# Row normalisation and weight folding of the cross-attention in one stage, with weights laid out turned and packed on the host

## The chip, the cores and the metric

The kernel runs on one core of a Trainium2 chip. The metric is the device time of one execution in microseconds (us), lower is better. Three runs of the kernel before gave 2005.3, 2008.43 and 2009.88 us, a median of 2008.43 us. Engines are named as the profile names them: PE is TensorE (PEld its weight loads), DVE VectorE, ACT ScalarE, POOL GpSimd, SP SyncE, which here only issues DMAs.

## The reference, cut to what matters

The program is one layer: cross-attention of 16 x 64 rows of `x` (width 256) over 1601 context rows per sequence, then a delta-rule layer, then a quantised feed-forward layer. The change touches only what stands ahead of the scores of the cross-attention.

```python
x = x + _L0_xattn_ref(_layernorm(x, axis=-1), ctx_512, Wq, w_kc_q, w_kc_kv, W_qr, W_kr, Wo)

# inside, H=16 heads, K=128, D_C=64, D_CQ=192, R=64
q_hk = (hidden_q @ Wq.T).reshape(b, s, H, K)
q_big = jnp.einsum('bshk,hkq->bshq', q_hk, w_kc_q)
q_r = jnp.einsum('bshq,hqr->bhsr', q_big, W_qr)
k_r = jnp.einsum('bld,hdr->bhlr', kv_rope, W_kr)
scores = jnp.einsum('bhsr,bhlr->bhsl', q_r, k_r)
ctx_lat = jnp.einsum('bhsd,hkd->bshk', ctx_c, w_kc_kv)
out = ctx_lat.reshape(b, s, H * K) @ Wo.T
```

Every step from `hidden_q` to the scores is linear, so both kernels multiply the weights of a head together first: one 256 x 64 map from the normalised row to the query that is compared with the context (Wq, w_kc_q, W_qr, W_kr folded), and one 64 x 256 map from the attended context to the output (w_kc_kv, Wo folded).

## The kernel before

The program is a chain of stages. Each opens its own SBUF tiles, PSUM banks and semaphores, holds a `nc.Block()` with one instruction list per engine, and ends with a barrier over all engines and a clearing of its semaphores. Nothing of a stage starts before the stage ahead of it has ended on every engine.

Three stages stand ahead of the attention:

- `load_phase` (line 92): one DMA of `x` into `resid` (1 MB, line 100), and the identity matrix on POOL.
- `norm_phase` (line 115) with the tag `n1_`: on DVE the row sums (150), the centring (152), the sums of squares (154) and the scaling (169), each over all 8 tiles of 128 rows at once; on ACT the squares (184) and the roots (186); on PE 16 transposes (204); then ACT copies the turned rows to `x_hi` (195) and DVE computes the rest `x_lo` (174). The pair hi and lo carries f32 accuracy through PE's faster one-pass type.
- `fold_phase` (line 211): a loop over 8 pairs of heads. SP loads a pair by 10 DMAs (lines 267 to 276), two pairs ahead at the start, later each set only when the queries of the pair that used the buffer are done (the wait on `q_done`, line 283). PE turns the weights by 14 transposes (`turn`, 289 to 310), ACT and DVE copy them out of PSUM (362, 365, 392). Then `maps` (312): the rope map (318), the output map (325), the latent map (332), the query map (341), with copies by ACT (369, 372, 375) and DVE (398, 400, 403) between them. Then `queries` (344): for each half of the 1024 rows 6 matmuls of 512 columns (351), two ACT copies (383), two DVE subtractions (414). Each engine runs `maps(n)`, `turn(n+1)`, `queries(n)` in this order, so pairs don't overlap except for `turn`.

The pairs are run by hardware loops (`Fori`), and because a loop's waits need positive values every semaphore is first raised by one in a small block of its own (`start_at_one`). `attention_phase` (429) follows; its first instructions are memsets on POOL (572) and DVE (844). It, and all that comes behind it, is not changed.

Of the kernel before, what the change touches and what calls it, by code (L numbers as in the profile page):

```python
# [86 lines left out]

def load_phase(nc, x, resid, ident):
    with ExitStack() as ctx:
        m = Pools(nc, ctx)
        x_loaded, ident_zero, ident_ready = m.sem("x_loaded"), m.sem("ident_zero"), m.sem("ident_ready")
        block = ctx.enter_context(nc.Block())

        @block.sync
        def _(sp):
            sp.dma_start(resid[:], x.rearrange("b t d -> (b t) d").rearrange("(n p) d -> p n d", p=P)).then_inc(x_loaded, 16)  # L100
            sp.wait_ge(x_loaded, 16)

        @block.gpsimd
        def _(pool):
            nc.gpsimd.memset(ident[:], 0.0).then_inc(ident_zero, 1)
            pool.wait_ge(ident_zero, 1)
            nc.gpsimd.affine_select(out=ident[:], in_=ident[:], compare_op=ALU.not_equal, fill=1.0, base=0,
                                    pattern=[[-1, P]], channel_multiplier=1).then_inc(ident_ready, 1)
            pool.wait_ge(ident_ready, 1)
# [101 lines left out]
def fold_phase(nc, w, ident, hi, lo, q_split, out_map):  # L211

    PAIRS = XH // 2
    HC = XQ // 2
    with ExitStack() as ctx:
        m = Pools(nc, ctx)  # L220
        wq = m.sb("f_wq", [P, 2, 2, D])
        kcq = m.sb("f_kcq", [P, 2, 2, XQ])
        kckv = m.sb("f_kckv", [P, 2, 2, XC])
        wqr = m.sb("f_wqr", [HC, 2, 4, XR])
        wkr = m.sb("f_wkr", [XC, 2, 2, XR])
        wo = m.sb("f_wo", [P, 2, DCH, 2 * XK])
        ropeT = m.sb("f_ropeT", [XR, 4 * HC + 2 * XC])
        kcqT = m.sb("f_kcqT", [HC, 2, 2, XK])
        woT = m.sb("f_woT", [P, 2, D])
        rope_map = m.sb("f_rope_map", [HC, 2, 2, XC])  # L230
        lat_map = m.sb("f_lat_map", [P, 2, XC])
        map_hi, map_lo = m.sb("f_map_hi", [P, DCH, P], F32R), m.sb("f_map_lo", [P, DCH, P], F32R)
        ps_rope, ps_kcq, ps_wo = m.ps("f_ps_rope", [P, 512]), m.ps("f_ps_kcq", [P, 512]), m.ps("f_ps_wo", [P, 512])
        ps_small, ps_map, ps_out = m.ps("f_ps_small", [P, 512]), m.ps("f_ps_map", [P, 512]), m.ps("f_ps_out", [P, 512])
        ps_q = m.ps("f_ps_q", [P, 2, 512])
        loaded = [m.sem(f"f_loaded{p}") for p in range(2)]
        passed, sp_passed = m.sem("f_passed"), m.sem("f_sp_passed")
        turned, rope_copied, kcq_copied, wo_copied = (m.sem("f_" + s) for s in ("turned", "rope_copied", "kcq_copied", "wo_copied"))
        rope_map_done, rope_map_copied, lat_done, lat_copied = (m.sem("f_" + s) for s in ("rope_map_done", "rope_map_copied", "lat_done", "lat_copied"))
        map_done, map_hi_copied, map_copied = (m.sem("f_" + s) for s in ("map_done", "map_hi_copied", "map_copied"))  # L240
        out_done, out_hi_copied, out_copied = (m.sem("f_" + s) for s in ("out_done", "out_hi_copied", "out_copied"))
        q_done, q_hi_copied, q_copied = (m.sem("f_" + s) for s in ("q_done", "q_hi_copied", "q_copied"))
        out_zeroed = m.sem("f_out_zeroed")
        start_at_one(nc, m.semaphores)
        block = ctx.enter_context(nc.Block())
        LOADS = 10

        def over_pairs(eng, prologue, maps, turn, queries):

            def step(i, more):  # L250
                for p in range(2):
                    n = i * 2 + p
                    maps(n, p)
                    if more or p == 0:
                        turn(n + 1, i + p, 1 - p)
                    queries(n, p)

            prologue()
            with eng.Fori(0, PAIRS // 2 - 1) as i:
                step(i, True)  # L260
            step(PAIRS // 2 - 1, False)

        @block.sync
        def _(sp):
            def load(n, p):
                rows = w["Wq"][bass.ds(n * 2 * XK, 2 * XK), :].rearrange("(h k) d -> k h d", k=XK)
                sp.dma_start(wq[:, p], rows).then_inc(loaded[p], 16)
                sp.dma_start(kcq[:, p], w["w_kc_q"][bass.ds(n * 2, 2)].rearrange("h k c -> k h c")).then_inc(loaded[p], 16)
                sp.dma_start(kckv[:, p], w["w_kc_kv"][bass.ds(n * 2, 2)].rearrange("h k c -> k h c")).then_inc(loaded[p], 16)
                for c in range(2):  # L270
                    for h in range(2):
                        part = w["W_qr"][bass.ds(n * 2 + h, 1), c * HC:(c + 1) * HC, :].rearrange("h c r -> (h c) r")
                        sp.dma_start(wqr[:, p, 2 * h + c, :], part).then_inc(loaded[p], 16)
                sp.dma_start(wkr[:, p], w["W_kr"][bass.ds(n * 2, 2)].rearrange("h c r -> c h r")).then_inc(loaded[p], 16)
                for c in range(DCH):
                    sp.dma_start(wo[:, p, c, :], w["Wo"][c * P:(c + 1) * P, bass.ds(n * 2 * XK, 2 * XK)]).then_inc(loaded[p], 16)

            for p in range(2):
                load(p, p)
            with sp.Fori(1, PAIRS // 2) as i:  # L280
                for p in range(2):

                    sp.wait_ge(q_done, past((i * 2 + p - 1) * 2))
                    waited(sp, sp_passed)
                    load(i * 2 + p, p)

        @block.tensor
        def _(pe):
            def turn(n, i, p):
                pe.wait_ge(loaded[p], past(i * (LOADS * 16) + LOADS * 16))  # L290

                pe.wait_ge(rope_copied, past(n))
                waited(pe, passed)
                for j in range(4):
                    nc.tensor.transpose(ps_rope[0:XR, j * HC:(j + 1) * HC], wqr[:, p, j, :], ident[0:HC, 0:HC])
                for h in range(2):
                    last = nc.tensor.transpose(ps_rope[0:XR, 4 * HC + h * XC:4 * HC + (h + 1) * XC], wkr[:, p, h, :], ident[0:XC, 0:XC])
                last.then_inc(turned, 1)
                pe.wait_ge(kcq_copied, past(n))
                for h in range(2):  # L300
                    for c in range(2):
                        o = (2 * h + c) * XK
                        last = nc.tensor.transpose(ps_kcq[0:HC, o:o + XK], kcq[:, p, h, c * HC:(c + 1) * HC], ident[:])
                last.then_inc(turned, 1)
# [116 lines left out]
        def _(pool):  # L421
            nc.gpsimd.memset(out_map[XC:P, :, 1, :].bitcast(F32), 0.0).then_inc(out_zeroed, 1)
            pool.wait_ge(out_zeroed, past(1))

def attention_phase(nc, ctx_in, cos_in, sin_in, ident, q_split):
# [1932 lines left out]
```

## Time and profile before

| | us |
|---|---|
| median of three runs | 2008.43 |
| the profiled execution | 2004.67 |
| its span in the trace | 2002.2 |
| start to the first instruction of `fold_phase` | 27.6 |
| `fold_phase` to the first instruction of `attention_phase` | 154.2 |
| attention and all that follows | 1820.4 |

The time of the profiled execution is 2.5 us more than its span, which holds what lies before the first and behind the last instruction. PE is busy for 84% of the span, DVE 58%, ACT 44%, POOL 40%. These shares are means over stages with different limits, so they say little of the 182 us that the change touches; for those the trace is read stretch by stretch.

### The profile page before, as it was taken

To read this page: it belongs to the slowest core of one execution; us is meant where nothing else is said; L and a number is where in the kernel's file an instruction comes from. 1 tells how busy PE (TensorE), PEld (TensorE's weight loads), DVE (VectorE), ACT (ScalarE), POOL (GpSimd) and SP (SyncE) were. 2 spreads that over 40 slices of the span, in tenths; PEclk is the share of its full clock that TensorE was granted. 3 is DMA by queue.
4 is the path that set the end of the run, shared out by engine and by line. 5 is a ranking of instruction groups with operands and counts; after the bars stand their busy time and mean duration, and the time that the engine had idled before them with its cause. 6 is when DMAs were issued, how large, how long until landed. Compare 5 with 4: busy or idle time off the path is not lost. (4 is left out here: it accounts for less than half of the span.)

```text
span 2002.2 us, 43091 instructions
## 1 busy us (share of the span) xinstructions
PE 1688.4 (84%) x18212; PEld 1378.3 (69%) x18212; DVE 1158.7 (58%) x1699; ACT 876.8 (44%) x1097; POOL 794.6 (40%) x939
## 2 busy tenths in 40 slices
PE   3674899999999998627899999999999999984934
PEld 2453577777777776525788888888888888883722
DVE  3323677777777774314465656666655566633487
ACT  2222245455454554023455455554545555432325
POOL 0001477768778675034433343334444333221000
PEclk9766699999999999858789999999999999996966
DMA  1113312112121110001111111111111111111010
GB/s 58 51 42 67 60 34 58 42 39 54 41 58 42 39 34 2 0 18 22 29 25 33 27 32 32 29 33 33 34 31 23 27 33 33 23 19 44 1 55 21
DMA packets 245110, 68.97 MB, mean 34 GB/s; under 512 B 217596, under 2 KB 240956, under 8 KB 244924
## 3 DMA queue, kind: packets, MB, share of 16 engines
q1 hardware_dynamic: 244924, 66.28, 15.9%
q8 instruction: 142, 2.33, 0.5%
q14 instruction: 44, 0.36, 0.1%
HBM read 39.75 MB, written 7.34 MB: 24 GB/s over the span
## 5 line engine op out<-in xcount | busy, mean ns | idle before, releaser
L854 DVE TENSOR_REDUCE a_chunk_max<-a_ps_r 128x1 f32<-128x402 f32 x512 | 287.4, 575 | 125.5 <-PE a_ps_r L673 114.9
L1741 DVE SCALAR_TENSOR_TENSOR d_conv<-d_pj,d_taps,d_conv 128x496 f32<-128x496 f32 (+5 forms) x384 | 279.2, 731 | 122.9 <-ACT d_conv L1585 113.8
L811 ACT ACTIVATE a_probs<-a_ps_s 128x1024 f32<-128x1024 f32 (+1 forms) x208 | 213.4, 1026 | 260.9 <-PE a_ps_s L701 251.2
L618 POOL TENSOR_TENSOR a_probs_lo<-a_probs 128x1024 bf16<-128x1024 f32 x128 | 241.2, 1894 | 70.3 <-ACT a_probs L811 70.0
L673 PE MATMUL a_ps_r<-a_k_both,a_q_twice 128*128 128x402 f32 x512 | 205.5, 408 | 30.0 <-DVE a_chunk_max L854 18.7
L700 PE MATMUL a_ps_s<-a_q_twice,a_k_both 128*128 128x512 f32 (+1 forms) x416 | 176.7, 425 | 0.0
L1476 PE MATMUL d_r<-d_raw_o,d_ot 96*128 96x256 f32 x512 | 165.6, 478 | 0.4 <-ACT d_ot L1647 0.4
L701 PE MATMUL a_ps_s<-a_q_max,a_k_hi 72*128 72x512 f32 (+1 forms) x416 | 165.4, 398 | 0.0
L717 PE MATMUL a_ps_acc<-a_v_hi,a_probs 128*128 128x65 bf16 (+1 forms) x1664 | 152.8, 195 | 0.8 <-ACT a_probs L811 0.7
L718 PE MATMUL a_ps_acc<-a_v_lo,a_probs 128*128 128x64 bf16 (+1 forms) x1664 | 150.6, 194 | 0.0
L673 PEld LDWEIGHTS a_ps_r<-a_k_both,a_q_twice 128*128 128x128 f32 x512 | 100.5, 196 | 65.4 <-DVE a_chunk_max L854 31.8
L1585 ACT ACTIVATE d_conv<-d_pj,d_taps 128x512 f32<-128x512 f32 (+1 forms) x128 | 87.3, 684 | 111.4 <-PE d_pj L1323 111.4
L1820 DVE TENSOR_TENSOR total<-total,d_r 128x1024 f32<-128x1024 f32 x32 | 39.1, 1222 | 166.0 <-PE d_r L1476 166.0
L717 PEld LDWEIGHTS a_ps_acc<-a_v_hi,a_probs 128*128 128x128 bf16 (+1 forms) x1664 | 112.4, 99 | 27.3 <-issue 10.8
L1476 PEld LDWEIGHTS d_r<-d_raw_o,d_ot 96*128 96x128 f32 x512 | 117.3, 242 | 20.0 <-issue 0.6
L867 DVE TENSOR_TENSOR a_probs_lo<-a_probs 128x1024 bf16<-128x1024 f32 (+1 forms) x80 | 106.2, 1342 | 22.7 <-ACT a_probs L811 22.3
L1224 POOL TENSOR_TENSOR d_qk_lo<-d_raw_qk,d_qk_hi 128x512 fp32r<-128x512 f32 x16 | 20.3, 1269 | 248.0 <-ACT d_qk_hi L1559 248.0
L718 PEld LDWEIGHTS a_ps_acc<-a_v_lo,a_probs 128*128 128x128 bf16 (+1 forms) x1664 | 115.3, 98 | 0.0
L1270 POOL TENSOR_TENSOR d_prod<-d_lanes,d_inv_both 128x15 f32<-128x15 f32 (+7 forms) x240 | 65.5, 273 | 116.4 <-DMA d_lanes<-blocks_out 98.9
L724 PEld LDWEIGHTS a_ps_acc<-a_v_hi,a_probs_lo 128*128 128x128 bf16 (+1 forms) x1664 | 64.5, 98 | 37.8 <-issue 32.7
L724 PE MATMUL a_ps_acc<-a_v_hi,a_probs_lo 128*128 128x65 bf16 (+1 forms) x1664 | 83.7, 195 | 0.6 <-DVE a_probs_lo L867 0.6
L700 PEld LDWEIGHTS a_ps_s<-a_q_twice,a_k_both 128*128 128x128 f32 (+1 forms) x416 | 77.4, 186 | 9.2
(346 smaller groups left out, 4009.0 us busy)
## 6 DMA issues: line engine op xcount, KB each, us to landing
a_q_twice<-q_split SPq DMA_DIRECT2D x32, 256.0 KB, 5.8
a_k_hi<-a_k_both SPq DMA_DIRECT2D x16, 400.2 KB, 3.9
a_kv<-in_ctx_dram SPq DMA_DIRECT2D x16, 384.0 KB
a_q_max<-q_split SPq DMA_DIRECT2D x16, 256.0 KB, 3.4
inv_back<-d_inv_both SPq DMA_DIRECT2D x16, 256.0 KB, 2.0
d_x_both<-inv_back SPq DMA_DIRECT2D x128, 32.0 KB, 2.4
d_raw_v<-in_L_attn_Wv_dram SPq DMA_DIRECT2D x16, 192.0 KB, 2.6
d_raw_g<-in_L_attn_Wg_dram SPq DMA_DIRECT2D x16, 192.0 KB, 2.6
```

The costliest lines, as they stand in the source:

```text
L618: nc.gpsimd.tensor_tensor(probs_lo[0:w, g % LO_RING, :], probs[0:w, g % RING, :], upper[0:w, g % RING, :], ALU.subtract).then_inc(s["lo_po ...
L673: last = nc.tensor.matmul(bank[:, 0:MC], q_twice[:, r, rows * P:(rows + 1) * P], k_both[:, p, c * MC:(c + 1) * MC], start=True, stop=True)
L700: nc.tensor.matmul(out, k_both[:, p, k * P:k * P + w], q_twice[:, r, cols], start=True, stop=False)
L701: last = nc.tensor.matmul(out, k_hi[:, p, k * P:k * P + w], q_max[:, p, cols], start=False, stop=True)
L717: nc.tensor.matmul(out, weights, v_hi[0:w, p, k, :], start=(k == 0 and j % 4 == 0), stop=False, skip_group_check=True)
L718: nc.tensor.matmul(out[:, 0:XC], weights, v_lo[0:w, p, k, :], start=False, stop=False, skip_group_check=True)
L724: last = nc.tensor.matmul(acc[:, j // 4, j % 4], probs_lo[0:w, g % LO_RING, j * P:(j + 1) * P], v_hi[0:w, p, k, :], start=False, stop=(k = ...
L811: nc.scalar.activation(probs[0:width(k), g % RING, :], ps_s[g % 2][0:width(k), :], ACT.Exp).then_inc(s["exp_done"], 1)
L854: nc.vector.tensor_reduce(chunk_max[:, rows, c:c + 1], bank[:, 0:MC], AX_X, ALU.max).then_inc(freed[u % 2], 1)
L867: nc.vector.tensor_tensor(probs_lo[0:w, g % LO_RING, :], probs[0:w, g % RING, :], upper[0:w, g % RING, :], ALU.subtract).then_inc(s["lo_dv ...
L1476: last = nc.tensor.matmul(out[:, k], ot[:, half, 2 * k + h, :], raw_o[:, h, :], start=(h == 0), stop=(h == 1))
L1741: ins = nc.vector.scalar_tensor_tensor(out=dst, in0=src[:, :, 0:T - d], scalar=taps[0:rows, t, TAPS - 1 - d:TAPS - d], in1=dst, op0=ALU.mu ...
```

## The change

The three stages ahead of the attention become one, `prepare_phase`, with one barrier at its end.

- The host lays out the six weights of a pair of heads as one 128 x 2112 array of f32 (1.08 MB, with zeros in it, against 0.92 MB in ten parts before): W_qr, W_kr, w_kc_q and Wo already turned, W_qr and W_kr of both heads stacked on the partitions with zeros beside, w_kc_kv twice side by side. All 8 pairs have a buffer of their own, so SP issues two DMAs for the halves of `x` and eight for the weights, and waits for nothing. The 14 transposes of a pair and their three copies are gone.
- The rope map contracts over 128 partitions in place of 64. The output map now comes out on 128 partitions (both copies at once), so that one DVE copy of 128 partitions takes the place of two of 64.
- The normalisation runs in two halves of 4 tiles. Its steps are put between those of pairs 0 and 1 in each engine's list.
- `rope_map`, `lat_map`, `map_hi`, `map_lo` and `ps_small` have two buffers. The queries of pair p-1 are put between the maps of pair p, one half at a time, in an order that is written out for each engine; the loops and the block that raises the semaphores are gone.

The core of the diff, with the order on PE, ACT and DVE:

```diff
-        load_phase(nc, ins["x"], resid, ident)
-                norm_phase(nc, "n1_", resid, ident, hi, lo)
-                fold_phase(nc, cross, ident, hi, lo, q_split, out_map)
+            prepare_phase(nc, ins["x"], ins["L0_xattn_packed"], resid, ident, q_split, out_map)
...
+            for half in range(2):
+                sp.dma_start(resid[:, tiles(half), :], rows[:, tiles(half), :]).then_inc(x_loaded[half], 16)
+            for p in range(PAIRS):
+                sp.dma_start(wts[:, p, :], packed[p]).then_inc(loaded[p], 16)
...
+            rope(0)
+            for p in range(PAIRS):
+                lat(p)
+                result_map(p)
+                if p == 1:
+                    turn(0)
+                    turn(1)
+                if p >= 1:
+                    queries(p - 1, 0)
+                query_map(p)
+                if p + 1 < PAIRS:
+                    rope(p + 1)
+                if p >= 1:
+                    queries(p - 1, 1)
+            for half in range(2):
+                queries(PAIRS - 1, half)
...
+            def queries(p, half):
+
+                need(pe, "map_ready", p + 1)
+                need(pe, "x_ready", DCH * (half + 1))
+                need(pe, "q_ready", 2 * (p - 1) + half + 1)
...
+            square(0)
+            rope_copy(0)
+            lat_copy(0)
+            square(1)
+            root(0)
+            root(1)
+            map_copy(0)
+            rope_copy(1)
+            lat_copy(1)
...
+                for c in range(DCH):
+                    x_copy(half, c)
...
+            for p in range(2, PAIRS):
+                lat_copy(p)
+                query_copy(p - 1, 0)
+                map_copy(p)
+                if p + 1 < PAIRS:
+                    rope_copy(p + 1)
+                query_copy(p - 1, 1)
...
+            centre(0)
+            centre(1)
+            variance(0)
+            normalise(0)
+            variance(1)
+            out_copy(0)
+            normalise(1)
+            map_rest(0)
+            out_copy(1)
...
+            for p in range(2, PAIRS):
+                out_copy(p)
+                query_rest(p - 1, 0)
+                map_rest(p)
+                query_rest(p - 1, 1)
```

Here `rope`, `lat`, `result_map` and `query_map` are the four parts of the old `maps` (318, 332, 325, 341); `turn` is now the transposing of the rows of `x` (204), and `query_copy` and `query_rest` are lines 383 and 414.

## Rows read from the trace of the kernel before

**Rows 1.** The page: busy time, share of the span and instructions; the granted clock.

```profile
PE 1688.4 (84%) x18212; PEld 1378.3 (69%) x18212; DVE 1158.7 (58%) x1699; ACT 876.8 (44%) x1097; POOL 794.6 (40%) x939
PEclk9766699999999999858789999999999999996966
```

**Rows 2.** Busy time by stretch (us): PE, PEld, DVE, ACT, POOL, granted clock, DMA, GB/s.

```profile
27.60:35.30 7.70, 0.00 (x0) 0.00 (x0) 0.00 (x0) 0.00 (x0) 3.50 (x1) 1.00 0.55 158
35.30:51.50 16.20, 15.71 (x62) 11.90 (x62) 3.86 (x6) 3.41 (x7) 0.00 (x0) 1.00 0.13 38
71.00:181.80 110.80, 80.94 (x316) 59.22 (x316) 37.56 (x57) 27.96 (x55) 0.00 (x0) 0.66 0.15 42
230.00:1160.00 930.00, 818.99 (x9446) 661.84 (x9447) 580.89 (x884) 429.17 (x518) 531.74 (x460) 0.92 0.16 33
```

**Rows 3.** Waits of PE from 27 to 182 us: total, times, longest.

```profile
PE f_ps_rope L295 <- DMA f_wo<-in_L_xattn_Wo_dram: 26.1, 7, 12.6
PE f_ps_q L351 <- DVE q_split L414: 18.4, 8, 2.4
```

**Rows 4.** Timeline of PE from 128.59 us: start, duration, engine, line.

```profile
128.59 0.80 PE L351 MATMUL f_ps_q<-x_hi,f_map_hi 128*128 128x512 f32 x1 [2.35 <-DVE q_split L414]
...
131.45 1.54 PE L318 MATMUL f_ps_small<-f_ropeT 64*96 64x64 f32 x8
132.92 1.97 PE L325 MATMUL f_ps_out<-f_woT,f_kckv 128*64 128x256 f32 x4
...
137.16 1.97 PE L341 MATMUL f_ps_map<-f_lat_map,f_wq 128*128 128x64 f32 x8 [0.37 <-ACT f_lat_map L372]
```

**Rows 5.** Timeline from 49.17 us, the same parts of earlier pairs.

```profile
49.17 0.63 PE L351 MATMUL f_ps_q<-x_lo,f_map_hi 128*128 128x512 f32 x1
...
53.88 0.50 PE L351 MATMUL f_ps_q<-x_hi,f_map_hi 128*128 128x512 f32 x1 [2.38 <-DVE q_split L414]
...
55.47 0.89 PE L318 MATMUL f_ps_small<-f_ropeT 64*96 64x64 f32 x8
55.66 1.21 ACT L383 ACTIVATE q_split<-f_ps_q 64x512 f32 x2 [2.81 <-PE f_ps_q L351]
56.29 1.08 PE L325 MATMUL f_ps_out<-f_woT,f_kckv 128*64 128x256 f32 x4
56.43 1.39 DVE L414 TENSOR_TENSOR q_split<-f_ps_q,q_split 64x512 f32 x2 [2.61 <-ACT q_split L383]
57.42 1.08 PE L332 MATMUL f_ps_small<-f_rope_map,f_kcqT 96*128 96x64 f32 x8
58.87 1.10 PE L341 MATMUL f_ps_map<-f_lat_map,f_wq 128*128 128x64 f32 x8 [0.37 <-ACT f_lat_map L372]
...
69.63 0.40 PE L351 MATMUL f_ps_q<-x_hi,f_map_lo 128*128 128x512 f32 x1
...
72.83 0.63 PE L351 MATMUL f_ps_q<-x_lo,f_map_hi 128*128 128x512 f32 x1
```

**Rows 6.** A group by line, 0 to 260 us: busy us, mean ns of one.

```profile
L398 DVE CAST out_map<-f_ps_out 64x512 f32 (+1 forms) x16 | 10.9, 684 | 7.0 <-PE f_ps_out L325 6.4
```

**Rows 7.** Timeline of the normalisation.

```profile
6.97 2.29 DVE L150 TENSOR_REDUCE n_stats<-resid 128x8 f32<-128x2048 f32 x1 [6.97 <-PEq L53]
...
11.82 1.91 ACT L184 ACTIVATE n_squares<-n_centred 128x2048 f32<-128x2048 f32 x1 [3.61 <-DVE n_centred L152]
...
13.75 1.28 ACT L186 ACT_TABLE_LOAD   x1
...
19.11 3.68 PE L204 MATMUL n_turned<-ident,n_centred 128*128 128x128 f32 x16 [19.11 <-DVE n_centred L169]
```

**Rows 8.** DMA rate from 0 to 35 us in 40 equal slices.

```profile
GB/s 0 0 89 264 389 382 75 0 0 0 0 0 0 0 0 0 0 0 0 0 0 0 0 0 0 0 0 0 0 0 0 0 20 234 288 135 36 75 186 295
```

**Rows 9.** Timeline at the end of `fold_phase` and the start of the attention.

```profile
178.25 0.48 PE L351 MATMUL f_ps_q<-x_hi,f_map_lo 128*128 128x512 f32 x1
...
181.82 0.15 POOL L572 MEMSET a_kv<- 128x64 f32 x1 [150.72 <-POOLq L53]
```

More of the change, by code:

```diff
@@ L205, in _, with prepare_phase @@
                 last.then_inc(turned_ready, 1)
-def fold_phase(nc, w, ident, hi, lo, q_split, out_map):
+FOLD = {"rope": 0, "kcq": 320, "wq": 832, "kckv": 1344, "wo": 1600, "width": 2112}
+def prepare_phase(nc, x, packed, resid, ident, q_split, out_map):
     PAIRS = XH // 2
     HC = XQ // 2
+    HALF = NT // 2
+    ROPE, KCQ, WQ, KCKV, WO, WIDTH = (FOLD[k] for k in ("rope", "kcq", "wq", "kckv", "wo", "width"))
     with ExitStack() as ctx:
         m = Pools(nc, ctx)
[L221 to L244, printed above, removed]
-        block = ctx.enter_context(nc.Block())
[L246 to L261, printed above, removed]
@@ L263, in _, with need, over_row, tiles @@
+        s = {k: m.sem("f_" + k) for k in names}
+        block = ctx.enter_context(nc.Block())
+        def need(eng, name, count):
+            if count > 0:
+                eng.wait_ge(s[name], count)
+        def over_row(v):
+            return v.unsqueeze(2).to_broadcast([P, HALF, D])
+        def tiles(half):
+            return slice(half * HALF, (half + 1) * HALF)
         @block.sync
         def _(sp):
[L265 to L285, printed above, removed]
+            rows = x.rearrange("b t d -> (b t) d").rearrange("(n p) d -> p n d", p=P)
+            for half in range(2):
+                sp.dma_start(resid[:, tiles(half), :], rows[:, tiles(half), :]).then_inc(x_loaded[half], 16)
@@ L287, in _, with rope @@
         @block.tensor
         def _(pe):
[L289 to L295, printed above, removed]
+            def rope(p):
+                pe.wait_ge(loaded[p], 16)
+                need(pe, "lat_copied", p - 1)
@@ L315, in maps, with lat @@
+                last.then_inc(s["rope_done"], 1)
+            def lat(p):
+                need(pe, "rope_copied", p + 1)
                 for h in range(2):
@@ L355, in _, with result_map @@
-            over_pairs(pe, lambda: turn(0, 0, 0), maps, turn, lambda n, p: queries(n))
+                        last = nc.tensor.matmul(ps_map[:, o:o + XC], wts[:, p, WQ + h * D + c * P:WQ + h * D + (c + 1) * P],
+                                                lat_map[:, p % 2, h * XC:(h + 1) * XC], start=True, stop=True)
+                last.then_inc(s["map_done"], 1)
+            def result_map(p):
+                need(pe, "out_ready", p)
+                for h in range(2):
+                    last = nc.tensor.matmul(ps_out[:, h * D:(h + 1) * D], wts[:, p, KCKV + h * 2 * XC:KCKV + (h + 1) * 2 * XC],
+                                            wts[:, p, WO + h * D:WO + (h + 1) * D], start=True, stop=True)
+                last.then_inc(s["out_done"], 1)
@@ L387, in _ @@
+            for half in range(2):
+                query_copy(PAIRS - 1, half)
         @block.vector
         def _(dve):
[L389 to L404 removed]
@@ L417, in _, with run @@
-            over_pairs(dve, lambda: turn(0, 0, 0), maps, turn, queries)
-            dve.wait_ge(q_copied, past(PAIRS * 2))
-        @block.gpsimd
-        def _(pool):
-            nc.gpsimd.memset(out_map[XC:P, :, 1, :].bitcast(F32), 0.0).then_inc(out_zeroed, 1)
-            pool.wait_ge(out_zeroed, past(1))
+            row_steps = [0]
+            def run(ins):
+                ins.then_inc(s["row_chain"], 1)
+                row_steps[0] += 1
+                dve.wait_ge(s["row_chain"], row_steps[0])
@@ L429, in attention_phase @@
+            for half in range(2):
+                query_rest(PAIRS - 1, half)
+            need(dve, "q_ready", 2 * PAIRS)
 def attention_phase(nc, ctx_in, cos_in, sin_in, ident, q_split):
```

260 lines of the change are left out of this document (146 added, 114 removed).

## The prediction

> **What bounds the kernel now.** The page comes first [rows 1]: PE is busy for 84% of 2002.2 us, and PE is the only engine near its limit. That is a mean over stages. The slices of the granted clock (each 50 us) fall to 0.6 and 0.7 between 50 and 200 us, so the head of the program differs from the rest. The change touches what lies ahead of the attention's first instruction at 181.82 us [rows 9], and behind it 1820.4 us remain unchanged. Next come the stretches [rows 2]: from 71 to 181.8 us PE is busy for 80.9 of 110.8 us at a mean grant of 0.66, DVE for 37.6, ACT for 28.0, DMA at a share of 0.15. No engine is full. The waits of PE say why [rows 3]: 26.1 us on the last of a pair's ten loads (12.6 of them the first time, the rest because a pair's loads are issued only when a buffer's queries are done) and 18.4 us, 8 times 2.3, where the second half's queries wait for the two subtractions of DVE. So the stage is a chain through PE, ACT and DVE in which a pair follows a pair, on a PE that runs half of the time at its lower clock.
>
> The two levels of the clock are read from the same parts of two pairs, from the start of a part to that of the next. Six query matmuls take 131.45 - 128.59 = 2.86 us at the low level (1.2 GHz) [rows 4] and 55.47 - 53.88 = 1.59 us at the high one (2.4 GHz) [rows 5]; the rope map 1.54 against 0.89, and the output and query maps 1.97 against 1.08 and 1.10; the latent map took 1.08 at the high level and is set to the 1.97 of its neighbours at the low one [rows 4, 5]. Without transposes a pair so costs PE 2 x 2.86 + 1.54 + 3 x 1.97 = 13.2 us low and 2 x 1.59 + 0.89 + 1.08 + 1.08 + 1.10 = 7.3 us high.
>
> **The change part by part.** I build the new stage's time up to its first queries (A), from there to its last matmul (B), and to the attention's first instruction (C).
>
> *Loads.* The queue moved `x` at up to 389 GB/s in rows of 1 KB [rows 8], the weights before, in ten small parts and with their latency, at 158 GB/s [rows 2]. The new rows are 8.4 KB, so I take 385 as nearest and keep 158 as the other end. `x` has landed at about 5.7 us [rows 8], its first half at about 4.4. A packed pair (1.08 MB, 18% more than before) then takes 2.8 us (6.9 at the other end): pair 0 is there at 8.6 us (12.6), the last at 28 (61). PE needs a pair only every 7.3 us at the fastest, so after pair 0 even the slow end is hidden behind PE. The cover would be gone only below 1.08 MB / 7.3 us = 148 GB/s.
>
> *A, the head.* Half a step of the normalisation costs half of its row: DVE 1.15 in place of 2.29, the squares 1.0 in place of 1.91 [rows 7]. DVE centres half 0 from 4.4 to 6.9 and half 1 to 9.4 us, and has the first variance at 10.8. The first root doesn't follow there: in ACT's list it stands behind the copies of pair 0 and `square(1)`. PE has pair 0's weights at 8.6; rope, its copy, lat, its copy at the low level end near 13.0, `square(1)` at 14.0, the table load of 1.28 us [rows 7] at 15.3, root(0) at 15.5. From here DVE is the chain: scale half 0 (17.0), variance of half 1 (18.4), ACT root(1) and the two copies behind it (19.5), PE lat(1) and result_map(1) at 1.97 each (23.6), 16 transposes of `x`. They took 3.68 us in one run [rows 7]; the second eight now wait until ACT and DVE have emptied the same two banks, some 0.6 us more, so the first queries begin at 28 us. Ends: 25 if the high level is granted during it, 34 with the slow loads and half a microsecond more per handover. Before, PE began with the first pair's transposes only at 35.3 us, as the weights were asked for after the normalisation had ended, at 27.6 [rows 2].
>
> *Removed.* Eight rounds of 14 transposes on PE, their copies on ACT and DVE, the barriers of two stages and the block that raises semaphores: all inside the 27.6 us and the old pairs, so they are counted by not being in the new sum. The output map's DVE copy is one of 684 ns in place of two [rows 6]; DVE isn't the bound, so this counts nothing.
>
> *B, from the first queries to the last matmul.* Left at 28 us are 16 query groups, 7 query maps, and 6 each of rope, lat and result_map. High: 16 x 1.59 + 7 x 1.10 + 6 x (0.89 + 1.08 + 1.08) = 25.4 + 7.7 + 18.3 = 51.4 us. Low: 45.8 + 13.8 + 32.9 = 92.5 us. Do the others keep up with 7.3 us? DVE needs 0.68 x 2 for the output map, at most another 0.68 for the narrower `map_lo` [rows 6] and 2 x 1.39 [rows 5], together 4.8 us; ACT 2 x 1.21 and three copies that are at most half as wide as the 0.6 us ones of that row [rows 5], so below 4.2. A bank of queries is used again 1.59 + 0.12 + 0.77 + 1.39 = 3.9 us after its start (53.88 to 57.82) [rows 5], and now PE has the other half, two maps or more in between, so the 2.3 us of waiting disappear. Every map's copy also has at least one query group or a map on PE behind which it hides; if the cover of one were too short, the wait would be what it is now at the query map, 0.37 us [rows 4]. I take B as PE's work alone.
>
> What is open is the clock. In the old stage PE was busy for 15.71 of 16.20 us from 35.3 on and still at the low level (a matmul of 512 columns took 0.63 us there), and got the high level only at 53.88 [rows 2, 5]. A fall came with a stop: 0.40 us at 69.63, and 0.63 at 72.83 behind one of the waits of 2.3 us [rows 3, 5]. So I take the low level for the first 20 us of B and then, as nothing stands any more, the high one: 20 us do 20 / 92.5 = 0.216 of the work, the rest is 0.784 x 51.4 = 40.3. B = 60.3 us, ends 51.4 and 92.5.
>
> The Trainium skill, TensorE: Matmul & The Clock Gate, section "Part 1: The HAM clock gate", has it that sustained activity of the array releases the throttle within microseconds. By that rule B would be 51.4; the row of 16.2 dense microseconds at the low level speaks against taking it so here, and it is the fast rival below.
>
> *C, the end.* From the last matmul's start to the attention 181.82 - 178.25 = 3.6 us, 3.1 from its end [rows 9]; the same copies, subtractions and barrier follow. POOL's memset of `out_map` (3.5 us [rows 2]) moves to the start, beside DVE's work, and nobody waits for it before the barrier.
>
> *Sum.* 28 + 60.3 + 3.1 = 91.4 us in place of 181.8: 90.4 us less. The profiled execution would go from 2004.67 to 1914.3. The median of the runs shown lies 3.8 us above the profiled one, and from it the sum gives 2008.4 - 90.4 = 1918.0, which I forecast.
>
> **The rivals.**
>
> *PE is released early (0.10).* A ends at 28 and B is 51.4: 82.5 us, 99.3 less, 1909. For it: in rows 5 all parts of a pair ran at the high level, and the new order has none of the long stops. Against it the 16.2 us of rows 2.
>
> *PE stays low (0.12).* The many 64-column matmuls keep the clock down although PE is full: 28 + 92.5 + 3.1 = 123.6, 58.2 less, 1950. For it: a mean grant of 0.66 over the old stage. Against it: from 53.88 on the same small matmuls ran high.
>
> *The wait moves (0.15).* The lists of PE, ACT and DVE are in order, and one copy that stands behind a late one stops PE: `lat_copy(p)` stands behind `query_copy(p-2, 1)`, and the query map waits for it. If a wait of the size of the old one, 2.3 us, stays in 7 pairs: 16 us more, 1934.
>
> *Instructions come late (0.02).* The loops become straight code, which must be fetched while 9.7 MB are in the DMA queues. If PE stood until the weights had landed at 28 us in place of 13: some 15 us, 1933. The page shows PE going through 18212 matmuls and as many weight loads of mostly straight code later with 84% busy, so fetching keeps up there, at small DMA shares. The Trainium skill, Runtime: NRT & Kernel Launch, section "Instruction fetch mechanics", says each sequencer fetches its next block through a DMA queue of its own while it runs the current one; it gives this rival its place, but no number here rests on it.
>
> *Slower after all (0.01).* The attention is PE's: 819 of 930 us busy at a grant of 0.92 [rows 2]. It starts from another state of the clock. If its grant fell, its time would go as 0.92 / grant: at 0.84 it is 930 x 0.92 / 0.84 = 1019 us, which takes back the 90; at 0.80 it is 1070, and the whole 1918 + 140 = 2058. Against it: its instructions and their order are the same, and before as after it begins with some 18 us in which PE stands for the first keys.
>
> *The change does less than it says.* If the new stage did not overlap pairs at all but only lost transposes and loads, a pair would take PE's 13.2 us at the low level and one wait of 2.3: 28 + 8 x 15.5 + 3 = 155 us, 1982. It would need a low clock and a moved wait at once, and I give it no chance of its own.
>
> **How the numbers follow.** Forecast 0.60 (1918), early release 0.10 (1909), low clock 0.12 (1950), a wait that moves 0.15 (1934), late instructions 0.02, slower 0.01. A's ends shift each by -3 to +6. The range for 8 in 10: below, early release with A at 25, 1906; above, past the moved wait and most of the way to the low clock, 1943. A measurement of this kernel can tell about 0.2% (4 us) from no change. All cases but the last are far on the faster side: faster 0.98, same 0.01, slower 0.01.
>
> **What would show it.** Right: the attention's first memset near 91 us; first queries near 28; from about 50 us on six query matmuls in 1.6 us with PE's stretches over 95% busy; no wait of PE on a DMA behind the first; DVE and ACT waiting for PE. Wrong: a pair of more than 8 us at the high level, with DVE or ACT as PE's releaser (a moved wait); 13 us per pair with a full PE (the clock); PE idle with "issue" while the DMA share is high (instructions); and an attention of other length than 1820 us, which no step here has.

## The result, and the profile after

The changed kernel takes 1894.54 us (median of 4 runs, 1893.39 to 1897.83) against 2006.87 us before (4 runs, 2000.0 to 2009.88): a ratio of 0.9449, 95% interval 0.9429 to 0.9468. The forecast was 1918.0 with a range from 1906: the direction was right, and the time lies 23.5 us below the forecast and outside the range. The profiled execution took 1893.39 us, with a span of 1891.7. The page of the kernel after, span, the engines' busy time, and PE and the granted clock by slices of 47 us, to be read beside [rows 1]:

```profile
span 1891.7 us, 42342 instructions
PE 1632.2 (86%) x18100; PEld 1344.4 (71%) x18100; DVE 1157.9 (61%) x1692; ACT 867.0 (46%) x1085; POOL 794.5 (42%) x939
PE   7589999999999984369999999999999999974924
PEclk9779999999999987578899999999999999987956
```

PE lost 112 matmuls (the 14 transposes of 8 pairs) and 56 us of busy time, far more than 112 transposes are worth: the rest is the same matmuls at the higher clock. The timeline of the kernel after, the points that carry the sum (start, duration, engine, line):

```profile
4.78 1.22 DVE L401 TENSOR_REDUCE f_stats<-resid 128x4 f32<-128x1024 f32 x1 [4.78 <-DMA resid<-in_x_dram]
8.86 1.54 PE L258 MATMUL f_ps_small<-f_wts 128*96 128x64 f32 x8 [8.86 <-DMA f_wts<-in_L_xattn_packed_dram]
15.41 0.20 ACT L349 ACTIVATE f_stats<-f_stats 128x4 f32<-128x4 f32 x1
25.77 0.48 PE L304 MATMUL f_ps_q<-x_hi,f_map_hi 128*128 128x512 f32 x1
...
31.77 0.58 PE L304 MATMUL f_ps_q<-x_hi,f_map_hi 128*128 128x512 f32 x1
33.34 1.00 PE L277 MATMUL f_ps_map<-f_lat_map,f_wts 128*128 128x64 f32 x8
34.18 0.84 PE L258 MATMUL f_ps_small<-f_wts 128*96 128x64 f32 x8
34.83 0.48 PE L304 MATMUL f_ps_q<-x_hi,f_map_hi 128*128 128x512 f32 x1
36.30 1.00 PE L267 MATMUL f_ps_small<-f_rope_map,f_wts 96*128 96x64 f32 x8
37.14 1.08 PE L284 MATMUL f_ps_out<-f_wts 128*128 128x256 f32 x4
37.87 0.59 PE L304 MATMUL f_ps_q<-x_hi,f_map_hi 128*128 128x512 f32 x1
...
69.76 0.40 PE L304 MATMUL f_ps_q<-x_hi,f_map_lo 128*128 128x512 f32 x1
73.34 0.15 POOL L611 MEMSET a_kv<- 128x64 f32 x1 [68.24 <-POOLq L53]
```

The attention's first memset stands at 73.34 us in place of 181.82 [rows 9], 108.5 us earlier; the span behind it is 1818.4 us in place of 1820.4, 2.0 less. A is 25.77 us, B runs from there to the end of the last query matmul, 69.76 + 0.40 = 70.16, so 44.4 us, and C is 3.2. From 31.77 to 37.87 us is one pair: 6.10 us. The busy times by stretch of the kernel after, in the columns of [rows 2]:

```profile
5.00:10.00 5.00, 1.15 (x7) 1.15 (x8) 4.86 (x7) 1.06 (x1) 0.10 (x1) 1.00 1.04 423
20.00:25.00 5.00, 3.96 (x18) 3.29 (x18) 3.77 (x6) 1.36 (x3) 0.00 (x0) 0.67 1.02 424
25.00:30.00 5.00, 5.00 (x36) 4.41 (x36) 3.40 (x6) 2.98 (x6) 0.00 (x0) 1.00 0.17 66
25.75:70.15 44.40, 43.86 (x275) 38.09 (x273) 33.03 (x51) 24.73 (x51) 0.00 (x0) 1.00 0.01 2
```

PE is busy for 43.86 of B's 44.40 us, all of it at a grant of 1.00; the old stage had 80.9 of 110.8 at 0.66 [rows 2]. The queue moves 423 GB/s and is done in the first microsecond of the row from 25 us. The waits of PE up to the attention, in the columns of [rows 3]:

```profile
PE f_ps_small L258 <- DMA f_wts<-in_L_xattn_packed_dram: 8.9, 1, 8.9
PE f_ps_small L267 <- ACT f_rope_map L330: 2.6, 2, 2.2
PE f_ps_turn L294 <- DVE x_lo L420: 1.0, 1, 1.0
PE f_ps_q L304 <- DVE f_map_lo L431: 0.3, 1, 0.3
PE f_ps_q L304 <- DVE q_split L440: 0.3, 1, 0.3
```

The two long rows of [rows 3] are gone; all waits but the last two lie in the head, ahead of the first queries.

### The profile page after: what moved, and what is told of

Same layout as the page of the kernel before. It is cut to its first block and busy times, and to the rows that moved or that the text cites. A ratio compares the mean times of both kernels' runs of the same rounds, so it can differ in the third digit from the quotient of the medians.

```text
span 1891.7 us, 42342 instructions
## 1 busy us (share of the span) xinstructions
PE 1632.2 (86%) x18100; PEld 1344.4 (71%) x18100; DVE 1157.9 (61%) x1692; ACT 867.0 (46%) x1085; POOL 794.5 (42%) x939
```

## The experiments

In every one the whole computation is done; transposes that are called unused write to banks that nobody reads. "Attention at" is the start of its first memset, 73.3 us after and 181.8 before. Ratios are to the kernel before, with 95% intervals. Each run's expectation stands as it was written.

**e1: pairs one behind the other.** The kernel after with all of a pair's maps and queries ahead of the next pair's (but for the next rope map); a query group still waits only for its own bank. PE's list, cut (those of ACT and DVE follow it):

```diff
-                lat(p); result_map(p); queries(p - 1, 0)
-                query_map(p); rope(p + 1); queries(p - 1, 1)
+                lat(p); result_map(p); query_map(p); rope(p + 1)
+                queries(p, 0); queries(p, 1)
```

> The kernel after with the pairs one behind the other on PE, ACT and DVE (maps of pair p, rope of p+1, both query groups of p), all else kept. The overlap theory: the gain comes from laying queries beside maps; undone, PE stands for about 1 us before each query group for map_copy and map_rest and 0.4 us before each query map, 8 x 1.4 = 11 us, so about 1905 us, with PE otherwise at the high level. The clock theory: the stops let the granted clock fall, a pair then costs 13 us in place of 6.1, and the time is near 1940 us.

Measured: 1900.83 us, 0.9484 (0.9458 to 0.9511), attention at 80.6. In the waits of PE `f_map_lo` appears with 4.4 us, and a pair takes 6.95 us in place of 6.10 (the query groups from 32.55 to 39.50). The granted clock reads 1.00 in the whole stage, but that is not so at its start: query matmuls took 0.63 us, the low level, until 27.6 us, 4.0 us into the queries, and 0.39 behind it. Interweaving the pairs is worth 7.3 us.

**e2: the old wait in the new order.** Each query group waits for the copies of the group just ahead of it, as before.

```diff
-                need(pe, "q_ready", 2 * (p - 1) + half + 1)
+                need(pe, "q_ready", 2 * p + half)
```

> The kernel after, but each query group waits until the group ahead of it has been copied out (as in the kernel before), though it writes another bank. A group is copied 2.3 us after its end, and 1.7 us of maps lie between, so PE should stand 0.6 us per group, 14 times: about +8 us, near 1903 us. If the wait of 18.4 us in the kernel before was what kept the clock low, the clock falls here too, and the time is above 1925 us.

Measured: 1910.47 us, 0.9531 (0.9507 to 0.9555), attention at 90.1. PE waits 12.5 us in 15 places:

```profile
PE f_ps_q L304 <- DVE q_split L440: 12.5, 15, 2.2
```

The first twelve are of 0.44 and 0.68 us, as expected; the last three, where no maps are left to lie between the groups, are of 1.36, 2.20 and 2.20 us and were left out of the expectation. The attention starts 16.8 us later. What is more than the 12.5 is the overlap of two parts that each stop breaks, and a start of the queries 1.2 us later (26.97) and at the low level until 28.8 us (0.63 us a matmul, though the grant reads 1.00). From there on the level is high. So this run shows that short stops did no harm; stops of the old size stand only at its end.

**e3: both.** The pairs in series and the old wait.

> Both edits: pairs one behind the other and each query group waiting for the copies of the group ahead. This is the old order on PE without transposes and with loads ahead. Stops add to 2.3 + 1.4 us per pair: if the clock stays high, 8 x 3.7 = 30 us, near 1924 us. If the stops pull the clock down (the clock theory), a pair costs 13 + 3 us in place of 6.1 and the time is near 1970 us. The granted clock of the stage is the number to read: 0.66 before, 0.97 after.

Measured: 1929.86 us, 0.9624 (0.9597 to 0.9651), attention at 110.4. The waits of PE are 17.6 us in 8 places and 2.9 in 5, 16.1 more than e1 has; the attention starts 29.8 us later than in e1. Most of the other 14 us is the clock, in busy times by stretch of e3:

```profile
30.00:35.00 5.00, 5.00 (x22) 4.64 (x22) 2.75 (x4) 1.45 (x4) 0.00 (x0) 0.50 0.00 0
35.00:40.00 5.00, 3.88 (x14) 2.77 (x13) 0.89 (x2) 1.79 (x4) 0.00 (x0) 0.50 0.00 0
45.00:50.00 5.00, 5.00 (x23) 4.64 (x23) 2.82 (x5) 0.89 (x3) 0.00 (x0) 0.50 0.00 0
55.00:60.00 5.00, 4.86 (x34) 4.34 (x34) 2.49 (x4) 1.85 (x4) 0.00 (x0) 1.00 0.00 0
```

A full PE does 22 matmuls in 5 us in the first row and 34 in the last.

**e4 and e5: the stages apart.** e4 is the kernel after with loading, normalisation and folding in three stages of their own, the fold still interwoven. e5 is that with e3's order and wait: the kernel before in all but the packed weights, loaded first, and straight code.

> The kernel after, but load and normalisation are stages of their own again, ahead of the fold; pairs overlapped as after, weights loaded from the start of the fold. The old order gave 11 us for merging (attention at 121.4 against 110.4 us). If merging and overlap are independent, attention starts at 73 + 11 = 84 us and the time is near 1906 us. If merging is worth more where pairs overlap (it brings the clock up before the queries), 1915 us or more.

> The kernel before in all but the packed weights: load and normalisation stages by themselves, then a fold stage with pairs in the old order and the old waits, weights packed and all loads issued at its start, no transposes, no loops. Against the run before it gives the worth of transposes, ten loads per pair and loops; against the serial strict run the worth of merging the normalisation. High clock: normalisation to 25 us, first weights at 30, 8 pairs of 9.8 us, attention at 115 us, so near 1940 us. Low clock: 16 us per pair, attention at 165 us, near 1988 us.

Measured: e4 1912.82 us, 0.9538 (0.9522 to 0.9554), attention at 91.7, 18.4 us behind the kernel after. e5 1943.47 us, 0.9699 (0.9668 to 0.973), attention at 121.4, 11.0 behind e3. So merging the stages is worth 11 to 18 us; e4 fell between the two values named for it. In the order in which the parts were undone, the starts of the attention split the change: 60.4 us from before to e5 (packing, no transposes, loads first), 11.0 for merging, 29.8 for the wait on one's own bank, 7.3 for interweaving.

**e6 and e10: the transposes by themselves.** 14 unused transposes of 128x128 per pair, in the kernel after (from pair 2 on) and in e5 (in all pairs).

```diff
+            def idle_turn(p):
+                for j in range(14):
+                    nc.tensor.transpose(ps_turn[j % 2][...], wts[...], ident[:])
```

> The kernel after with 14 transposes of 128 columns put back per pair from pair 2 on, between rope and the second query group; their results are not used and nobody waits for them. If a transpose costs PE its time at the high level (8 took 1.16 us), 6 x 14 x 0.14 = 12 us: 1906 us. If transposes are what held the clock at the low level in the old stage, the six pairs run at 13 + 3 us in place of 6.1: 1950 us.

> The old-order kernel with packed weights (1943 us, attention at 121.4) with 14 transposes per pair put back on PE ahead of the query groups, results not used. They lie partly in the 1.2 us that PE waits for the map's rest. Cost at the high level 8 x (1.9 - 1.2) = 6 us: 1949 us. If they bring back the old mean grant of 0.66, some 8 x (3.2 + 3) = 50 us: above 1975 us.

Measured: e6 1905.98 us, 0.9493 (0.9472 to 0.9515), attention at 82.8, 9.5 us later: 0.6 of it in the head, the rest in 6 pairs that take 7.58 us each in place of 6.10, so 1.5 us for 14 transposes on a full PE. e10 1945.57 us, 0.9702 (0.9686 to 0.9718), attention at 122.5, only 1.1 us behind e5. There the transposes fill PE's 3.7 us of waits for `f_map_lo`, and at the high level a pair takes 10.13 us in place of 9.36, some 6 us in 8 pairs; about 5 of them came back through the clock, 1.00 in every 5 us from 45 to 80, where e5 has 0.69 from 65 to 70 and 0.51 from 85 to 90.

**e7 and e11: buffers.** A load waits for the queries of an earlier pair: in the kernel after of pair p-3, in e5 of pair p-2.

```diff
             for p in range(PAIRS):
+                need(sp, "q_done", 2 * (p - 2))
```

(p - 1 in e11.)

> The kernel after, but the weights of a pair are issued only when the queries of the pair three ahead of it are done. A load then has about 4.1 us before PE needs it and takes about 4.7 (2.6 of transfer and 2 of latency), so PE stands some 0.6 us in 5 pairs: 1898 us. If spreading the loads costs clock as it did in the old order (22 us for a single extra wait of 2.4 us), 1910 us or more. If issuing everything first is worth nothing once PE is full, 1895 us.

> The same old-order kernel with packed weights, each load issued only when the queries of the pair two ahead of it are done, as in the kernel before. One pair takes 2.6 us at 425 GB/s and some 2 us to start. PE has 3.7 us of other work between (lat, result and query map with their waits) before it needs the weights in rope, so it should stand 1 to 2 us per pair, 6 times: 1950 us. If these stops bring down the clock as the loads did before, above 1965 us. The kernel before lost 26.1 us in such waits.

Measured: e7 1901.43 us, 0.9476 (0.9454 to 0.9498), attention at 79.4, clock 1.00. The loads now end a wait of PE 6 times, 13.8 us with the first 9.3. e11 1964.16 us, 0.9791 (0.9774 to 0.9807), attention at 143.5, 22 us behind e5, although a load ends only one wait beyond the first, of 2.4 us. The timelines of PE show why; first e5, then e11:

```profile
44.60 0.77 PE L315 MATMUL f_ps_q<-x_hi,f_map_hi 128*128 128x512 f32 x1 [2.20 <-DVE q_split L429]
...
47.30 1.15 PE L279 MATMUL f_ps_small<-f_rope_map,f_wts 96*128 96x64 f32 x8
48.28 1.08 PE L296 MATMUL f_ps_out<-f_wts 128*128 128x256 f32 x4
```

```profile
44.61 0.77 PE L316 MATMUL f_ps_q<-x_hi,f_map_hi 128*128 128x512 f32 x1 [2.20 <-DVE q_split L430]
...
47.31 1.80 PE L280 MATMUL f_ps_small<-f_rope_map,f_wts 96*128 96x64 f32 x8
48.90 1.59 PE L297 MATMUL f_ps_out<-f_wts 128*128 128x256 f32 x3
```

Up to here both PEs did the same work at the same times within 0.02 us. e5 is granted the high level at 47.3 us and e11 first at 73.4, for a microsecond and a half. What PE has done does not alone decide when the level rises. These are one profiled execution each, and one thing beside PE differs: from 33 to 47 us the queue moves over 400 GB/s in e5 and nothing in e11. Traffic alone does not bring the level, as e15 below has a DMA share of 0.53 beside a grant of 0.66.

**e13, e14, e16: the same work at other times.** e5 with a load waiting for pair p-4 (e13); with the loads issued 1.75 us later, behind half of the memset (e14); that and e11's wait (e16). In e11, e13 and e16 the loads are also spread over the stage.

> The old-order kernel with packed weights (1943 us with all loads first, 1964 us two pairs ahead), each load issued when the queries of the pair four ahead are done: PE waits for no load. If stops of PE on loads made the difference, 1943 us. If the loads' traffic, spread beside PE's work, or its absence at 33 to 47 us, holds the clock down, 1955 us or more.

> The old-order kernel with all loads first, its loads issued 1.75 us later (behind a memset), so that all of PE's bursts in the fold fall 1.75 us later. If the level follows from what PE does, 1943 + 2 = 1945 us. If it hangs on where in time the bursts fall, the rise at 47 us may come one or two pairs later: 1950 to 1965 us.

> The same shift with loads two pairs ahead (1964 us unshifted). If the level follows from the work and the loads, 1964 + 2 = 1966 us. If it hangs on where the bursts fall, it may rise at the first pair as the other did: 1945 to 1955 us.

Measured: 1946.31 us, 0.9694 (0.9665 to 0.9724); 1952.74, 0.9745 (0.972 to 0.9769); 1958.9, 0.9758 (0.974 to 0.9775). With e5 and e11 that is a spread of 1943 to 1964 us for one list of matmuls under the same waits of a pair. The shift of 1.75 us alone brings the attention's start from 121.4 (e5) to 130.3 us (e14) and the median up by 9 us, though the intervals of the two just overlap. So in the old order the level seems to hang on when things fall in time, and 10 us of such a kernel's time say little about an edit.

**e12, e15, e17: the kernel before, one cause at a time.** e12 changes one line, so that the second half's queries wait for the copies of the pair ahead only. e15 gives all ten loads of all pairs a buffer of their own and issues them first (loops unrolled). e17 is both.

```diff
-                    pe.wait_ge(q_copied, past(n * 2 + half))
+                    pe.wait_ge(q_copied, past(n * 2))
```

> The kernel before with one edit: the second query group no longer waits for the copies of the first, which lie in another bank; nothing else. The waits of 18.4 us go. If only the waits count: about 1990 us. If, as in the packed serial order, taking them away also keeps the clock up (there 29 us for 17.6 us of waits): 1975 us. If the load waits of up to 5 us in every pair keep the clock low anyway and the copies behind take their place: 1998 us.

> The kernel before with its ten-part loads of all 8 pairs issued first into buffers of their own, and the loops written out; transposes, copies and the strict wait kept. Issuing 80 loads takes SP some 42 us, 5.3 us per pair, so PE waits for none after the first. If only the waits count: 26.1 - 12.6 = 13.5 us less than before, 1993 us. If the load waits also held the clock down, as the step from loads first to loads two ahead in the packed order (22 us) says, 1970 us.

> The kernel before with all loads first in buffers of their own, and with the second half's queries waiting only for the copies of the pair ahead: both of its long waits are gone, its transposes, copies, shapes and order remain. If stops of PE hold the clock at its low level, it is high from the second pair on: the attention starts near 125 us (a pair of some 9 us) and the time is near 1950. If the old stage's own work (small and narrow matmuls behind transposes and copies) holds it low, only the 16.9 us of waits go: the attention starts near 161 us and the time is near 1986.

Measured: e12 1979.38 us, 0.9862 (0.9838 to 0.9887), attention at 156.8. The wait on `q_split` is gone and part of it comes back at the loads, the 26.1 us of [rows 3] having become:

```profile
PE f_ps_rope L295 <- DMA f_wo<-in_L_xattn_Wo_dram: 36.2, 7, 12.9
```

e15 1996.85 us, 0.9948 (0.9928 to 0.9968), attention at 177.8 in the profiled execution, which was the slowest of the four (2003.12 us). The load waits of 13.2 us behind the first are gone. The median is 9.0 us below the kernel before and the attention starts only 4.0 us earlier:

```profile
PE f_ps_q L344 <- DVE q_split L407: 16.9, 8, 2.1
PE f_ps_rope L288 <- DMA f_wo<-in_L_xattn_Wo_dram: 12.9, 1, 12.9
```

e17 1943.02 us, 0.9689 (0.9666 to 0.9711), attention at 124.6. Alone the two edits bring the attention's start forward by 4.0 and 25.0 us, together by 57.3; by the medians of each round it is 9.0 and 27.7 alone and 63.4 together. Either way the two are worth far more together than one by one. The busy times by stretch, e15 and then e17:

```profile
35.60:50.00 14.40, 13.91 (x59) 10.99 (x60) 3.86 (x6) 3.40 (x7) 0.00 (x0) 1.00 0.60 164
50.00:75.00 25.00, 20.42 (x75) 14.79 (x74) 8.68 (x13) 7.33 (x14) 0.00 (x0) 0.66 0.53 153
75.00:110.00 35.00, 30.05 (x111) 21.96 (x110) 11.84 (x18) 9.17 (x18) 0.00 (x0) 0.60 0.00 1
```

```profile
35.60:50.00 14.40, 13.99 (x59) 11.07 (x60) 3.86 (x6) 3.42 (x7) 0.00 (x0) 1.00 0.58 162
50.00:75.00 25.00, 23.90 (x150) 18.65 (x149) 16.66 (x25) 12.27 (x25) 0.00 (x0) 1.00 0.54 153
75.00:110.00 35.00, 33.90 (x181) 27.06 (x180) 18.89 (x29) 15.32 (x30) 0.00 (x0) 0.80 0.00 1
...
75.00:80.00 5.00, 5.00 (x23) 4.09 (x22) 1.12 (x2) 2.00 (x4) 0.00 (x0) 0.66 0.00 2
```

The same transposes, copies and shapes, and the same DMA share. In the second stretch PE does 150 matmuls in place of 75. From e15 to e17, 16.9 us of waits go and the attention starts 53.3 us earlier; the other 36 us are the clock. (The 1.00 of both first rows is no high level: a group of eight rope matmuls took 1.54 us in them, as in [rows 4].) So the stops account for most of the low level, as the expectation tied to them had it.

They don't account for all of it. From 75 us on the level of e17 falls once in the queries of each of the last five pairs or just ahead of them, for some 3.6 us, with a full PE; the first fall is the last row above and this stretch of its timeline, and below it stand all of PE's waits behind the first load:

```profile
74.74 0.49 PE L288 MATMUL f_ps_rope<-ident,f_wqr 96*64 96x96 f32 x4
...
75.39 0.83 PE L296 MATMUL f_ps_kcq<-ident,f_kcq 128*96 128x128 f32 x4
...
77.30 0.63 PE L344 MATMUL f_ps_q<-x_lo,f_map_hi 128*128 128x512 f32 x1
...
79.54 0.39 PE L344 MATMUL f_ps_q<-x_lo,f_map_hi 128*128 128x512 f32 x1
```

```profile
PE f_ps_map L334 <- ACT f_lat_map L365: 2.9, 8, 0.4
PE f_ps_q L344 <- DVE f_map_lo L396: 0.9, 1, 0.9
```

A pair takes 8.68 us before these falls begin (61.81 to 70.49) and 10.28 with them (80.77 to 91.05), so they cost about 8 us. No stop of more than 0.4 us lies ahead of the first four of them; the wait of 0.9 us comes just before the fifth. What brings them is not known: the narrow shapes and the transposes of the old stage are still there, so its own work is not ruled out as a cause of this part.

**e18: the old shapes.** e10 with its transposes in the narrow shapes of before, and the output map on 64 columns with two DVE copies.

> The old order of pairs with 14 unused transposes per pair in the old narrow shapes in place of full ones, and the output map on 64 columns with two DVE copies, as before. If the narrow shapes keep the clock low, the mean grant in the stage falls to 0.6 to 0.8, the attention starts at 140 us or later and the time is 1963 or more. If shapes say nothing, it is as the same order with full transposes: attention at 122 to 126 us, 1946 to 1950.

Measured: 1950.42 us, 0.9738 (0.9689 to 0.9787), single runs from 1943.5 to 1962.8, attention at 131.3 in the profiled one. It lies between the two cases, within the spread of e5, e13 and e14; from 50 to 70 us the grant is 1.00 with these shapes, so they don't forbid the high level. Whether they make it rarer stays open, as the falls of e17 do.

**e8 and e9: further.** e8 reorders the head: the squares have two tiles, so that the second half's don't wait for the variance of the first; ACT's first root ahead of `lat_copy(0)`, the transposes of a half of `x` beside the maps of pair 1, 6 weight buffers. e9 adds the attention's tables and first context rows, loaded behind the weights and rotated by POOL during the preparation, 5 weight buffers.

```diff
-            square(0); rope_copy(0); lat_copy(0); square(1); root(0); root(1)
+            square(0); rope_copy(0); square(1); root(0); lat_copy(0); root(1)
...
-            turn(0); turn(1)
+            turn(0); lat(1); turn(1); result_map(1)
```

> The kernel after with another order at its head: both squares before the roots, roots ahead of or beside pair 0's copies, rows turned before the second pair's output map; six weight buffers in place of eight to make room for the second squares tile. The first queries should start at 22 us in place of 25.8: 1891 us. If DVE and ACT are as late for the turned rows as before, no change: 1894.5 us.

> The same head order, and the attention's tables and its first context rows are loaded and rotated on POOL during the preparation (five weight buffers). The kernel after has PE standing for 20 us at the start of the attention, of which the loads take 8.5 and POOL's four operations 6 us. If these lie on the path as the timeline has it, 14 us less than the head order alone: 1877 us. If the queries' own load and the copies of the keys take their place, 6 us less: 1885 us.

Measured, 5 runs each: e8 1889.81 us, 0.9417 (0.9398 to 0.9436), first queries at 21.81 and attention at 69.5. e9 1878.61 us, 0.9367 (0.9346 to 0.9387), the fastest of all. The wait of PE for the first keys, in the kernel after and in e9:

```profile
PE a_ps_r L702 <- POOL a_split_keys L642: 21.4, 1, 21.4
```

```profile
PE a_ps_r L717 <- POOL a_split_keys L660: 6.3, 1, 6.3
```

e9 takes most of its gain from this wait. Once PE is full in the preparation it is the next gap, 20.8 us long in the kernel before too.

## Why the prediction was wrong

The forecast for the profiled execution was 1914.3 us, and it took 1893.4. The 20.9 us between them: A 2.2, B 15.9, C -0.1, the rest of the span 2.0, and what lies around the span 0.8. A further 2.6 us of the median's miss is that the median lay 1.2 us above the profiled execution and not 3.8.

**B, the clock: the step that failed, 8.9 us.** "So I take the low level for the first 20 us of B." It was never low in B. 20 us at the low level were to do 0.216 of B, which at the high level is 11.1 us, so the step put in 8.9 us. The row it rested on, 15.71 us of 16.20 busy at the low level [rows 2], was a true observation carried to the wrong place. In the kernel after PE starts 17 us ahead of the first queries, and that time at the low level was already spent in A. Its matmuls reach the high level within the rope map at 16.04 us (1.04 us, against 1.54 low), are low again from about 20, behind a stop of 2.2 us (a grant of 0.50 from 20 to 23), and high from about 23.3 on, 2.5 us before B begins.

That B had nothing of the low level is in part luck. With the same list of PE up to the first queries, e6 and e7 also begin B high, but e2 is low for 1.9 us of it; with other heads it is 0 in e8, 0.8 us in e9, 1.6 in e4 and 4.0 in e1. In all of these the level is high from there to the end of B. So the low stretch to put into B was 0 to 4 us, and not 20; its exact length does not follow from PE's list, as one list gave 0 and 1.9 us. Early release, which got 0.10, has the level that happened, but its B of 51.4 us is 7.0 too long as well. Its reason, that none of the long stops is left, is borne out in part for the old stage: with one of the two stops that stage stays mostly low (e15), without both it runs high from its second pair to 75 us and then falls once in a pair (e17).

The rule of the Trainium skill, TensorE: Matmul & The Clock Gate, section "Part 1: The HAM clock gate", that sustained activity releases the throttle within microseconds, gave the better value, B = 51.4. The traces go both ways on it: the level is high 7 us after PE's first matmul in the kernel after, but in e17 not until 51.6 us, 16 behind its first at 35.64, with a PE that had stood for less than 1 us. And e5 and e11 show the same PE history with a rise in one and none in the other.

**B, the cost of a pair: 7.0 us.** At the high level B was forecast as 51.4 and was 44.4. A pair was 7.3 us "from the start of a part to that of the next", but only the queries were taken so. For the maps the durations stood in the sum, and durations of a pipelined PE overlap: the rope map of 0.89 us starts at 55.47 and the next map at 56.29, 0.82 later [rows 5]. After, the parts from start to start are 1.57 and 1.47 for the query groups and 0.84, 0.65, 0.84 and 0.73 for the query, rope, latent and output maps, 6.10 us together. The maps' 3.06 in place of 4.15 are most of it. The same mistake is in A: lat(1) and result_map(1) were 2 x 1.97 and took 22.29 - 19.25 = 3.04, 0.4 of the difference by this overlap (1.76 and 1.81 for the same maps of pair 0, low throughout, from 10.87 to 14.44) and the rest by the clock.

**A: 25.8 in place of 28.** The chain held as worked out: first weights at 8.86 (8.6), root(0) behind ACT's list at 15.41 (15.5). The loads ran at 423 GB/s in place of 385, with no part in the end of A. The 2.2 us are 0.9 for the maps just named, 0.8 for the 16 transposes, half of them at the high level (3.5 us in place of 4.3), and 0.5 for a start of lat(1) that was 0.4 us earlier than worked out, and rounding.

**C, and what was hidden.** 3.2 for 3.1. No wait for a weight behind the first, no wait for the output map, POOL's memset unseen. Cover for the loads mattered less than the sum says even when it went: e7 lost about 0.9 us for each of five late loads.

**The other rivals.** A moved wait of 2.3 us in 7 pairs did not come; PE waited 0.3 us twice. Taken on purpose (e2), a stricter wait cost 16.8 us; that this meets the 16 worked out for 7 waits of 2.3 is chance, as it is made of 15 waits, most of 0.44 and 0.68. The many small matmuls did not keep the clock low in the kernel after. Straight code was no hindrance: PE started with the weights. The attention kept its length within 2 us. One reading was off and nothing in the sum rests on it: a mean grant of 0.66 between levels of 0.5 and 1.0 is two thirds of the time at the low level, not half.

**What stays open.** In the order of before the same matmuls with the same stops gave 1943 to 1964 us (e5, e11, e13, e14, e16), and in the new order twelve stops of 0.44 and 0.68 us (e2) and five of some 0.9 (e7) left the clock alone. With the new stage's work and no stop of the old size between pairs, the level was high behind the first 4 us of B in every variant tried (e1, e2, e4, e6, e7, e8, e9). With the old stage's work it was not (e17). Which stop costs the level, what a full PE loses it by in e17, and whether the DMA traffic has a part in the rise were not settled.

## What to carry to other kernels

Sum a full PE from start to start of its parts, never from durations. Before a low stretch of the clock is put into a stage, count what the engine has been doing ahead of it, and give the stretch a range: 0 to 4 us here. When two waits alternate, take both away before judging either: here they brought the attention forward by 4 and 25 us alone and by 57 together, with most of the surplus in the clock. And where a stage's time varies by 20 us with a shift of a load, compare variants by where the clock rose, before crediting the edit.

## What the runs showed of the hardware that was not expected

- The rise of TensorE's clock does not follow from PE's own history alone: e5 and e11 agree within 0.02 us up to 47.3 us and then differ in their level, for most of the next 26 us: 1943 against 1964 us.
- The granted clock of a stretch can read 1.00 while the matmuls run at the low level: 13.99 of 14.40 us busy in e17 from 35.6 on, with 59 matmuls. The durations decide. The same holds for e1 and e2 up to 27.6 and 28.8 us.
- The level can fall without a stop: in e17 once in each of the last five pairs, with 5.00 of 5 us busy and a grant of 0.66 from 75 to 80, and no wait above 0.4 us ahead of it.
- Rows of 8.4 KB were moved at 421 to 427 GB/s, against 389 at most in rows of 1 KB [rows 8].
- 14 unused transposes per pair cost 1.5 us on a full PE (e6); in an order with stops they cost 1.1 us in all 8 pairs, as the level was high for longer (e10).
